# Graph attention layer on eight cores: a new opening, a new place for the adjacency looks, and a later issue of the second half's adjacency

## The chip, the cores and the metric

The kernel runs on the 8 cores of one Trainium2 chip. Each core works on one graph of the batch by itself, and no core talks to another. The metric is the device time of the slowest core in microseconds (us). Each core has five engines with instruction streams of their own: TensorE (PE, matmuls), VectorE (DVE), ScalarE (ACT), GpSimd (POOL) and SyncE (SP, which here only issues DMAs). They wait for each other through semaphores. An engine takes its instructions in the order of the program, so an instruction that waits holds up all that stand behind it on that engine.

## The reference

For each graph: N = 2048 nodes, D = 256 features, H = 4 heads of 64 features, and an adjacency matrix of zeros and ones.

```python
h = einsum('bnd,hde->bhne', x, W)
e_src = einsum('bhne,hte->bhtn', h, a_src); e_dst = the same with a_dst
weight[i, j] = leaky_relu(e_src[i] + e_dst[j], 0.01)     # where adj[i, j] == 1
weight = where(adj == 0, -1e9, weight)
out = relu(softmax(weight) @ h + bias) + h
out = layernorm_per_head(out) * gamma + beta
result = layernorm(x + out)
```

## The kernel before

**Tiling.** The 2048 rows of the result are split into two halves; half and head give eight units n = 0 to 7 (`ORDER`, four heads of half 0, then four of half 1). The 2048 neighbours j are split into four chunks q = 0 to 3 of 512. Softmax is done without the exponential of a matrix: an edge either lies above the kink of the leaky ReLU or below it, and in each case the exponential is a product of a row factor and a column factor. So for each unit and chunk the kernel needs two masks, `Gm` (edge and above) and `Lm` (edge and below), as operands of matmuls against features scaled by the column factors (`Xh`).

**Per unit n and chunk q.** ScalarE's `compare(n, q)` writes the comparison of scores into slot q of `Us` (four instructions, line 412); it needs the row scores of the unit, `sB`, in one of three slots, and slot q of `Us` free again, which is the wait on `gl_done` (`U_SLOTS` is 4). VectorE's `masks(n, q, w)` makes `Gm` and `Lm` of w chunks (lines 631 and 632), and raises `gl_done`. TensorE's `sums(n, q)` multiplies them with `Xh[h]` into PSUM. VectorE's `unit(n)` takes the finished unit out of PSUM (lines 647 to 663), `head_stats(n)` its mean and variance. For n from 1 on, VectorE's loop runs `masks(n, 0)`, `masks(n, 2)`, `unit(n - 1)`, `head_stats(n - 1)`, two chunks to a call. GpSimd makes `Xh` in `operands` (lines 333 to 335, three instructions for one of two factors): for head 0 in four groups counted by `x_prep0`, for heads 1 to 3 in two groups each, counted by `x_prep`, 1 to 6. Then GpSimd applies each head's normalisation and affine (`head_apply`).

**Guards.** `look(m)` ORs adjacency chunk m into `seen` (line 638, seven in all), `largest` takes the largest feature (line 715), `score_guard` and `edge_guard` turn these into a flag; with the flag set, a general slow path would run. Before, the looks stand in units 2 to 6, `largest(2, ...)` in unit 5 and `score_guard` in unit 6.

**Adjacency.** Chunks m = 0 to 3 (half 0) and 4 to 7 (half 1) come by `load_edges(m)` (line 325), DMAs that GpSimd issues, 512 KB each after a conversion from int32 to 8 bits. The first four are issued at the start, the other four between the operands of heads 1 and 2. `masks(4, 0)` needs chunks 4 and 5, `masks(4, 2)` needs 6 and 7.

**SP's queue.** After the input loads, SP waits for the column of scores (`rows_set`), writes it to DRAM, and reads it back broadcast to 128 partitions as `sB` of units 2, 3, ... (`load_scores(n)`, line 286; from n = 3 on it waits until the compares of unit n - 3 are done). Between these stand the two halves of x again for the residual (`xr`, line 296, 1 MB each). Each half of `xr` waited for adjacency chunk 5 or 7; `load_scores(4)` stood behind the first half, `load_scores(5)` behind the second.

**Opening.** The scores of units 0 and 1 aren't read back, but spread by matmuls of the score weights with x (`spread_scores`, eight matmuls of 512 columns each). VectorE's opening interleaves taking features out of PSUM (`take_features`, line 616), `masks(0, q, 1)`, taking the spread (`take_spread`, line 605) and the mean (`mean_first`, `mean_rest`).

Of the kernel before, what the change touches and what calls it, by code (L numbers as in the profile page):

```python
# [17 lines left out]
P = 128  # L18
# [21 lines left out]
OPERAND_ORDER = (0, 2, 1, 3)  # L40
# [39 lines left out]
def fast_pass(nc, flag, y_out, x, x_cols, adj_cols, w_rows, w_cols, a_cols, bias, gamma, beta, out):  # L80

# [23 lines left out]
    with ctx:  # L105
# [160 lines left out]
        def _(sp):  # L266
# [22 lines left out]
            load_scores(3)  # L289

            sp.wait_ge(h_full, TILES)
            sp.wait_ge(sB_full, 4)
            sp.wait_ge(x_summed, Q)
            for half in range(HALVES):
                sp.wait_ge(adj_in[2 * half + 5], 16)
                sp.dma_start(xr[:, half * HT:(half + 1) * HT, :], rows_of(x)[:, half * HT:(half + 1) * HT, :]
                             ).then_inc(xr_in[half], 16)
                load_scores(4 + half)
# [13 lines left out]
        def _(pool):  # L312
# [51 lines left out]
            for i, q in enumerate(OPERAND_ORDER):  # L364
# [23 lines left out]
        def _(act):  # L388
# [11 lines left out]
            def compare(n, q):  # L400
# [9 lines left out]
                wait(act, gl_done, k + 1 - U_SLOTS)  # L410
# [51 lines left out]
        def _(pe):  # L462
# [20 lines left out]

            def scores(q):
# [36 lines left out]
            pe.wait_ge(sB_set, 2)  # L521
            for c in range(2):
                spread_scores(1, c)
            pe.wait_ge(xtot_done, 1)
            pe.wait_ge(rows_set, 1)
# [4 lines left out]
            for i in range(12, TILES):  # L530
                project(i)
            pe.wait_ge(h_out, TILES)
            pe.wait_ge(hs_done, 1)

            def sums(n, q, tiles_of=range(HT)):

                h, k = ORDER[n][1], 4 * n + q
                pe.wait_ge(gl_done, k + 1)
                if n == 0:
                    pe.wait_ge(x_prep0, max(OPERAND_ORDER.index(i) for i in range(q + 1)) + 1)  # L540
                elif n < H and q % 2 == 0:
                    pe.wait_ge(x_prep, 2 * (h - 1) + q // 2 + 1)
# [4 lines left out]
                for t in tiles_of:  # L547
                    bank, base = 4 * (n % 2) + t // 2, t % 2 * 2 * PAIR
                    g, l = base, base + lower_at(n)
                    for c in range(4):  # L550
                        upper, lower = (m[:, k % MASK_SLOTS, t * P:(t + 1) * P, c] for m in (Gm, Lm))
                        v = Xh[h][:, 4 * q + c]
                        first = q == 0 and c == 0 and t % 2 == 0
                        final = q == Q - 1 and c == 3
# [12 lines left out]
                    if q == Q - 1:  # L567
# [18 lines left out]
        def _(dve):  # L586
# [35 lines left out]
            def masks(n, q, w=2):  # L622

                m, k = ORDER[n][0] * Q + q, 4 * n + q
# [4 lines left out]
                dve.wait_ge(u_done, k + w)  # L629
# [180 lines left out]
            take_features(11)  # L810
            masks(0, 1, 1)
# [15 lines left out]
            for n in range(1, UNITS):  # L827
                masks(n, 0)
                if 2 <= n <= 4:
                    look(n - 1)  # L830
                if n == 4:
                    look(4)
                if n == 5:
                    largest(2, HT, HT)
                    look(5)
                    look(6)
                if n == 6:
                    score_guard()
                    look(7)
# [5 lines left out]
                masks(n, 2)  # L845
                if n >= 2:
                    head_factors(n - 2)
# [54 lines left out]
def general_pass(nc, flag, stored, x, adj, w, a_src, a_dst, bias, gamma, beta, out):  # L902
# [11 lines left out]
    with ctx:  # L914
# [84 lines left out]
        block = ctx.enter_context(nc.Block())  # L999
# [263 lines left out]
```

## Time and profile before

| | us |
| --- | --- |
| median of 3 runs | 233.31 |
| runs | 232.42 to 234.33 |
| profiled execution, device time | 234.25 |
| its span, slowest core (core 1) | 232.5 |
| spans of the eight cores | 228.3 to 232.5 |

| engine, core 1 | busy us | share of the span |
| --- | --- | --- |
| PE, matmul | 188.6 | 81% |
| ACT | 185.5 | 80% |
| DVE | 181.3 | 78% |
| POOL | 139.5 | 60% |

The profile has a page for the slowest core, and the trace can be asked for the instructions of any core in order of time, for who waited for whom, and for each DMA from its issue to its landing. Times are us from the start of the core's span. No engine is busy all the time, so shares alone don't tell what bounds the kernel; the stages have different limits.

### The profile page before, as it was taken

What the parts mean: (1) busy time and instruction counts of PE and PEld (TensorE: products, weight loads), DVE (VectorE), ACT (ScalarE), POOL (GpSimd) and SP (SyncE); (2) the same over time, 40 slices, a digit from 0 to 9 for tenths busy, and PEclk for the clock granted to TensorE, in tenths of its full rate; (3) what the DMA queues carried; (4) which work ended last, traced back from release to release, by engine and by line L of the source; (5) the groups of instructions that cost most, each with busy time, mean ns of one, the idle gap of its engine ahead of it and who ended that gap; (6) DMA issues with size and microseconds to landing.
All of it is one profiled execution on the core that took longest, in us unless ns stands there. A gap on an engine that the chain in (4) does not pass through costs nothing.

```text
span 232.5 us, 8563 instructions; the slowest of 8 cores (228.3 to 232.5 us)
## 1 busy us (share of the span) xinstructions
PE 188.6 (81%) x3858; PEld 178.2 (77%) x3858; DVE 181.3 (78%) x379; ACT 185.5 (80%) x175; POOL 139.5 (60%) x114
## 2 busy tenths in 40 slices
PE   8999989759968886499999999999979877994000
PEld 8787755659958886499999999999979877994000
DVE  2122766999669990199999999999999999998940
ACT  2469988999999999981999999999999995034140
POOL 1040008899899998999999999801800680389200
PEclk9985888886886888568888888888889997999555
DMA  5979999330395749982900200000000000002223
GB/s 119 300 117 84 82 82 88 81 125 3 22 70 42 57 115 154 99 78 36 341 7 4 80 16 3 6 3 3 3 3 6 3 4 3 3 3 93 90 89 104
DMA packets 7962, 15.22 MB, mean 65 GB/s; under 512 B 624, under 2 KB 5488, under 8 KB 7920
## 3 DMA queue, kind: packets, MB, share of 16 engines
q0 software_dynamic: 1152, 4.19, 22.9%
q1 hardware_dynamic: 6624, 10.16, 15.3%
q8 instruction: 32, 0.52, 0.9%
q10 hardware_dynamic: 144, 0.26, 0.3%
q14 instruction: 10, 0.08, 0.1%
HBM read 25.04 MB, written 2.16 MB: 117 GB/s over the span
## 4 chain that ended last, share of the span: by engine, by line
DVE 45%; PE 29%; POOL 15%; issue 7%; ACT 1%; DVEq 0%; POOLq 0%
DVE Lm L632 11%; DVE Gm L631 9%; PE acc L500 6%; POOL Tt L333 5%; POOL Xh L335 5%; POOL Xh L334 5%; PE acc L565 3%; PE acc L563 3%; PE acc L481 3%; DVE seen L638 3%; PE acc L465 3%; PE acc L561 2%; PE acc L559 2%; DVE st L681 2%; PE acc L556 2%
## 5 line engine op out<-in xcount | busy, mean ns | idle before, releaser
L412 ACT ACTIVATE Us<-sB,dpos 128x1024 fp8e4<-128x1024 f32 x128 | 167.9, 1434 | 8.1 <-DVE Lm L632 5.2
L563 PE MATMUL acc<-Xh,Lm 128*128 128x65 f16 x1024 | 145.9, 206 | 5.6 <-issue 5.6
L565 PE MATMUL acc<-Xh,Lm 128*128 128x65 f16 x1024 | 145.7, 203 | 0.0
L563 PEld LDWEIGHTS acc<-Xh,Lm 128*128 128x128 fp8e4 x1024 | 106.1, 104 | 5.8 <-issue 5.8
L565 PEld LDWEIGHTS acc<-Xh,Lm 128*128 128x128 fp8e4 x1024 | 109.4, 107 | 0.0
L556 PE MATMUL acc<-Xh,Gm 128*128 128x130 f16 x512 | 75.1, 241 | 9.2 <-POOL Xh L335 4.6
L559 PE MATMUL acc<-Xh,Gm 128*128 128x65 f16 x512 | 70.9, 199 | 6.0 <-DVE Lm L632 6.0
L561 PE MATMUL acc<-Xh,Gm 128*128 128x65 f16 x512 | 70.9, 201 | 0.0
L556 PEld LDWEIGHTS acc<-Xh,Gm 128*128 128x128 fp8e4 x512 | 54.6, 107 | 10.0 <-issue 8.1
L559 PEld LDWEIGHTS acc<-Xh,Gm 128*128 128x128 fp8e4 x512 | 52.1, 102 | 6.7 <-DVE Lm L632 6.7
L561 PEld LDWEIGHTS acc<-Xh,Gm 128*128 128x128 fp8e4 x512 | 51.7, 101 | 0.0
L632 DVE SCALAR_TENSOR_TENSOR Lm<-Us,Mt 128x2048 uint32<-128x2048 uint32 (+1 forms) x18 | 46.7, 2596 | 0.0
L631 DVE TENSOR_TENSOR Gm<-Us,Mt 128x2048 uint32<-128x2048 uint32 (+1 forms) x18 | 41.4, 2299 | 2.7 <-ACT Us L412 2.5
L333 POOL TENSOR_TENSOR Tt<-hx,Bx 128x520 f32<-128x520 f32 (+1 forms) x20 | 28.4, 1422 | 22.1 <-DVE hx L616 20.9
L342 POOL TENSOR_TENSOR xT<-xT,betaB 128x512 f32<-128x512 f32 x8 | 11.3, 1412 | 36.0 <-DVE rs L690 35.9
L335 POOL TENSOR_TENSOR Xh<-Tt,Xh 128x520 f16<-128x520 f32 (+1 forms) x20 | 26.7, 1336 | 1.7
L334 POOL TENSOR_SCALAR Xh<-Tt 128x520 f16<-128x520 f32 (+1 forms) x20 | 21.2, 1059 | 1.8
L500 PE MATMUL acc<-We,xT 128*128 128x264 f32 (+1 forms) x64 | 20.3, 486 | 0.0
L500 PEld LDWEIGHTS acc<-We,xT 128*128 128x128 f32 x64 | 15.6, 248 | 3.3
L647 DVE TENSOR_TENSOR low<-acc,rowf 128x520 f32<-128x520 f32 (+1 forms) x9 | 5.5, 609 | 12.7 <-PE acc L568 12.7
L358 POOL TENSOR_TENSOR xT<-xT,hx 128x512 f32<-128x512 f32 x7 | 14.0, 2000 | 0.5
L616 DVE COPY hx<-acc 128x256 f32<-128x256 f32 x16 | 6.7, 422 | 9.1 <-PE acc L500 9.0
(117 smaller groups left out, 205.7 us busy)
## 6 DMA issues: line engine op xcount, KB each, us to landing
Mt<-adj_cols POOLq DMA_DIRECT2D x8, 512.0 KB, 17.2
sB<-score_rows SPq DMA_DIRECT2D x6, 512.0 KB, 7.8
xT<-x_cols SPq DMA_DIRECT2D x4, 512.0 KB, 8.3
xT<-x SPq DMA_DIRECT2D x2, 1024.0 KB, 8.9
out<-xT SPq DMA_DIRECT2D x1, 1024.0 KB, 4.5
out<-xT SPq DMA_DIRECT2D x1, 512.0 KB, 3.0
out<-xT SPq DMA_DIRECT2D x1, 384.0 KB, 3.1
wc<-w_cols ACTq DMA_DIRECT2D x1, 256.0 KB, 3.1
```

What stands on the lines that cost most here:

```text
L333: chain(G.tensor_tensor(t, hx[:, ts, h, :], factors, ALU.mult))
L334: chain(G.tensor_scalar(hi, t, 1.0, 0.0, ALU.mult, ALU.add))
L335: return G.tensor_tensor(lo, t, hi, ALU.subtract)
L412: last = nc.scalar.activation(Us[:, q, :, c], sB[:, n % SCORE_ROWS, :], ACT.Relu, bias=dpos[:, h, 4 * q + c:4 * q + c + 1], scale=BIG, sat ...
L500: last = nc.tensor.matmul(acc[:, i % 4, 0:cols], xT[:, t // 4, kb, t % 4 * P:(t % 4 + 1) * P], We[:, kb, 0:cols], start=(kb == 0), stop=(k ...
L556: nc.tensor.matmul(acc[:, bank, g:g + PAIR], upper, v[:, 0:PAIR], start=first, stop=False, skip_group_check=True)
L559: nc.tensor.matmul(acc[:, bank, g:g + E1], upper, v[:, 0:E1], start=first, stop=False, skip_group_check=True)
L561: nc.tensor.matmul(acc[:, bank, g:g + E1], upper, v[:, E1:PAIR], start=False, stop=False, skip_group_check=True)
L563: nc.tensor.matmul(acc[:, bank, l:l + E1], lower, v[:, PAIR:PAIR + E1], start=False, stop=False, skip_group_check=True)
L565: last = nc.tensor.matmul(acc[:, bank, l:l + E1], lower, v[:, PAIR + E1:2 * PAIR], start=False, stop=final, skip_group_check=True)
L631: V.tensor_tensor(words(Gm, slot, w), u, edge_words(m, w), ALU.bitwise_and)
L632: V.scalar_tensor_tensor(words(Lm, slot, w), u, 0xFFFFFFFF, edge_words(m, w), ALU.bitwise_xor, ALU.bitwise_and).then_inc(gl_done, w)
```

## The change

1. `spread_rows` takes the place of `spread_scores` for head 1: the scores already stand transposed in `rowsS`, and a column of the identity, broadcast as weights, spreads a row of 128 scores; eight matmuls of 128 columns. TensorE projects the last four feature tiles right behind it, and the mean (`mean_full`) comes after them.
2. Unit 0 takes its chunks in the order 0, 2, 1, 3 (`FIRST_ORDER`) in `masks` and `sums`, as GpSimd already did in `operands`. VectorE's opening becomes: spread, masks of chunk 2, four feature tiles, masks of chunk 1, mean, masks of chunk 3. Since slot 1 of `Us` is masked third, `compare(1, 1)` waits for `gl_done` 3 where it waited for 2. The wait on `hs_done` moves to the last chunk of unit 0.
3. The looks: `look(1)` stands in unit 1, `largest(2, ...)`, `score_guard` and `look(2)` to `look(4)` in unit 2, after `masks(2, 2)`; `look(5)` to `look(7)` and `edge_guard` stay in units 4 to 6.
4. The second half's adjacency chunks are issued before the groups of heads 2 and 3: chunk 4 after `x_prep` 2, chunk 5 after 3, chunk 6 after 4, chunk 7 after 5. Before, it was chunk 4 ahead of `x_prep` 1, and chunk 7 after `x_prep` 3.
5. SP reads the first half of `xr` as soon as x's columns are used, then `load_scores(3)` and `load_scores(4)`, waits for chunk 7, and issues the second half of `xr` and `load_scores(5)`.
6. The general pass's block gets `no_gpsimd_drain=True`.

```diff
-            load_scores(3)
-
             sp.wait_ge(h_full, TILES)
-            sp.wait_ge(sB_full, 4)
+            sp.wait_ge(sB_full, 2)
             sp.wait_ge(x_summed, Q)
-            for half in range(HALVES):
-                sp.wait_ge(adj_in[2 * half + 5], 16)
+            def load_rows(half):
                 sp.dma_start(xr[:, half * HT:(half + 1) * HT, :], rows_of(x)[:, half * HT:(half + 1) * HT, :]
                              ).then_inc(xr_in[half], 16)
-                load_scores(4 + half)
+            load_rows(0)
+            load_scores(3)
+            load_scores(4)
+            sp.wait_ge(adj_in[7], 16)
+            load_rows(1)
+            load_scores(5)
             for n in range(6, UNITS):
                 load_scores(n)
...
             for h in range(1, H):
                 for g in range(2):
-                    if h < 3:
-                        load_edges(2 + 2 * h + g)
+                    if h > 1:
+                        load_edges(2 * h + g)
                     chain(operands(h, 0, 8 * g, 8))
...
-                wait(act, gl_done, k + 1 - U_SLOTS)
+                wait(act, gl_done, 3 if k == 5 else k + 1 - U_SLOTS)
...
+            def spread_rows(h, c):
+                for t in range(4 * c, 4 * c + 4):
+                    row = 2 * TILES * h + t
+                    last = nc.tensor.matmul(acc[:, SPREAD + c, t % 4 * P:(t % 4 + 1) * P], ident[:, row:row + 1].to_broadcast([P, P]),
+                                            rowsS[:], start=True, stop=True)
+                last.then_inc(sB_full, 1)
...
             take_features(11)
+            take_spread(1)
+            masks(0, 2, 1)
+            for i in range(12, TILES):
+                take_features(i)
             masks(0, 1, 1)
-            take_spread(1)
-            take_features(12)
             mean_first()
-            take_features(13)
-            mean_rest(0)
-            take_features(14)
-            mean_rest(1)
-            take_features(15)
-            masks(0, 2, 1)
+            for i in range(2):
+                mean_rest(i)
             masks(0, 3, 1)
...
             for n in range(1, UNITS):
                 masks(n, 0)
-                if 2 <= n <= 4:
-                    look(n - 1)
-                if n == 4:
-                    look(4)
-                if n == 5:
-                    largest(2, HT, HT)
-                    look(5)
-                    look(6)
+                if 4 <= n <= 6:
+                    look(n + 1)
                 if n == 6:
-                    score_guard()
-                    look(7)
                     edge_guard()
...
                 masks(n, 2)
+                if n == 1:
+                    look(1)
+                if n == 2:
+                    largest(2, HT, HT)
+                    score_guard()
+                    for m in range(2, 5):
+                        look(m)
                 if n >= 2:
                     head_factors(n - 2)
                 unit(n - 1)
...
-        block = ctx.enter_context(nc.Block())
+        block = ctx.enter_context(nc.Block(no_gpsimd_drain=True))
```

## Rows read from the trace of the kernel before

**Rows 1.** Head of the page: span of the slowest core, spans of all.
```profile
span 232.5 us, 8563 instructions; the slowest of 8 cores (228.3 to 232.5 us)
```

**Rows 2.** Timeline of ScalarE, core 1: start us, us, instruction, count, [idle before <-releaser].
```profile
39.41 41.64 ACT L412 ACTIVATE Us<-sB,dpos 128x1024 fp8e4<-128x1024 f32 x32 [0.92 <-DVE sB L605]
...
109.83 21.11 ACT L412 ACTIVATE Us<-sB,dpos 128x1024 fp8e4<-128x1024 f32 x16 [5.21 <-DVE Lm L632]
...
130.99 21.16 ACT L412 ACTIVATE Us<-sB,dpos 128x1024 fp8e4<-128x1024 f32 x16
...
173.59 21.07 ACT L412 ACTIVATE Us<-sB,dpos 128x1024 fp8e4<-128x1024 f32 x16
```

**Rows 3.** Timeline of VectorE, core 1, units 1 to 3 and the end.
```profile
67.55 0.70 DVE L647 TENSOR_TENSOR low<-acc,rowf 128x520 f32<-128x520 f32 x1 [1.79 <-PE acc L568]
...
81.33 3.11 DVE L631 TENSOR_TENSOR Gm<-Us,Mt 128x2048 uint32<-128x2048 uint32 x1
...
97.78 0.70 DVE L647 TENSOR_TENSOR low<-acc,rowf 128x520 f32<-128x520 f32 x1 [10.16 <-PE acc L568]
...
104.20 2.38 DVE L631 TENSOR_TENSOR Gm<-Us,Mt 128x2048 uint32<-128x2048 uint32 x1
...
152.26 2.27 DVE L715 TENSOR_REDUCE guard<-hx 128x1 f32<-128x2048 f32 x1
...
172.10 0.15 DVE L741 TENSOR_TENSOR guard<-mmb 128x4 f32<-128x4 f32 x1
...
196.72 2.29 DVE L631 TENSOR_TENSOR Gm<-Us,Mt 128x2048 uint32<-128x2048 uint32 x1
```

**Rows 4.** Waits of TensorE, core 1: us in total, times, longest.
```profile
PE acc L563 <- issue: 5.6, 1, 5.6
```

**Rows 5.** Looks, from the view of tile Mt: count, ns min/median/max.
```profile
L638 DVE TENSOR_TENSOR seen<-seen,Mt x6: 1208/1658/2299, 109.7 to 173.1; 128x1024 uint32<-128x1024 uint32 x6
```

**Rows 6.** Timeline of the opening, core 1: masks of chunk 1, spread of head 1.
```profile
34.27 4.38 PE L481 MATMUL acc<-xT,We 128*128 128x512 f32 x8
...
34.83 1.22 DVE L631 TENSOR_TENSOR Gm<-Us,Mt 128x1024 uint32<-128x1024 uint32 x1
...
35.96 1.64 DVE L632 SCALAR_TENSOR_TENSOR Lm<-Us,Mt 128x1024 uint32<-128x1024 uint32 x1
```

**Rows 7.** Costliest groups of the page: taking feature tiles; count | busy us, mean ns | idle.
```profile
L616 DVE COPY hx<-acc 128x256 f32<-128x256 f32 x16 | 6.7, 422 | 9.1 <-PE acc L500 9.0
```

**Rows 8.** DMA issues, core 1, at 13.8 us: adjacency chunk 2, us to landing.
```profile
Mt<-adj_cols POOLq DMA_DIRECT2D x1, 512.0 KB, 24.6
```

**Rows 9.** Timeline of GpSimd, core 1, last instructions of `x_prep` 4 and 5.
```profile
98.33 1.15 POOL L335 TENSOR_TENSOR Xh<-Tt,Xh 128x520 f16<-128x520 f32 x1
...
104.53 3.05 POOL L335 TENSOR_TENSOR Xh<-Tt,Xh 128x520 f16<-128x520 f32 x1
```

**Rows 10.** Timeline of GpSimd, core 7: first and last instruction of the group of `x_prep` 5.
```profile
99.03 3.12 POOL L333 TENSOR_TENSOR Tt<-hx,Bx 128x520 f32<-128x520 f32 x1
...
112.69 1.13 POOL L335 TENSOR_TENSOR Xh<-Tt,Xh 128x520 f16<-128x520 f32 x1
```

**Rows 11.** Timeline of VectorE, core 7: last instructions of `masks(3, 0)` and `masks(3, 2)`.
```profile
101.15 3.15 DVE L632 SCALAR_TENSOR_TENSOR Lm<-Us,Mt 128x2048 uint32<-128x2048 uint32 x1
...
108.95 3.16 DVE L632 SCALAR_TENSOR_TENSOR Lm<-Us,Mt 128x2048 uint32<-128x2048 uint32 x1
```

**Rows 12.** DMA issues, core 1, 71 to 81 us: one adjacency chunk, us to landing.
```profile
Mt<-adj_cols POOLq DMA_DIRECT2D x1, 512.0 KB, 10.3
```

**Rows 13.** Timeline of SP, core 1: second half of `xr`, then `load_scores(5)` and on.
```profile
108.50 0.38 SPq L296 DMA_DIRECT2D xT<-x  x1
108.93 22.35 SPq L286 DMA_DIRECT2D sB<-score_rows  x3
```

**Rows 14.** DMA issues, core 1, at 108.9 us: `load_scores(5)`, us to landing.
```profile
sB<-score_rows SPq DMA_DIRECT2D x1, 512.0 KB, 7.5
```

**Rows 15.** DMA issues, core 1, at 226 us: the last store, us to landing.
```profile
out<-xT SPq DMA_DIRECT2D x1, 128.0 KB, 3.7
```

More of the change, by code:

```diff
@@ L39 @@
 FEATURE_ORDER = list(range(8, 16)) + list(range(8))
-OPERAND_ORDER = (0, 2, 1, 3)
+FIRST_ORDER = (0, 2, 1, 3)
 MASK_SLOTS = 6
@@ L363, in _ @@
             pool.wait_ge(bx_done, 1)
-            for i, q in enumerate(OPERAND_ORDER):
+            for i, q in enumerate(FIRST_ORDER):
                 pool.wait_ge(h_out, FEATURE_ORDER.index(4 * q + 3) + 1)
@@ L521, in _ @@
             pe.wait_ge(sB_set, 2)
+            pe.wait_ge(rows_set, 1)
             for c in range(2):
-                spread_scores(1, c)
+                spread_rows(1, c)
+            for i in range(12, TILES):
+                project(i)
             pe.wait_ge(xtot_done, 1)
-            pe.wait_ge(rows_set, 1)
             for kb in range(KB):
@@ L529, in _, with sums @@
             last.then_inc(mean_full, 1)
-            for i in range(12, TILES):
-                project(i)
             pe.wait_ge(h_out, TILES)
-            pe.wait_ge(hs_done, 1)
-            def sums(n, q, tiles_of=range(HT)):
-                h, k = ORDER[n][1], 4 * n + q
+            def sums(n, i, tiles_of=range(HT)):
+                h, k = ORDER[n][1], 4 * n + i
+                q = FIRST_ORDER[i] if n == 0 else i
                 pe.wait_ge(gl_done, k + 1)
                 if n == 0:
-                    pe.wait_ge(x_prep0, max(OPERAND_ORDER.index(i) for i in range(q + 1)) + 1)
-                elif n < H and q % 2 == 0:
+                    pe.wait_ge(x_prep0, i + 1)
+                if (n, i) == (0, Q - 1):
+                    pe.wait_ge(hs_done, 1)
+                if 0 < n < H and q % 2 == 0:
                     pe.wait_ge(x_prep, 2 * (h - 1) + q // 2 + 1)
@@ L552, in sums @@
                         v = Xh[h][:, 4 * q + c]
-                        first = q == 0 and c == 0 and t % 2 == 0
-                        final = q == Q - 1 and c == 3
+                        first = i == 0 and c == 0 and t % 2 == 0
+                        final = i == Q - 1 and c == 3
                         if wide(n):
@@ L566, in sums @@
                                                 stop=final, skip_group_check=True)
-                    if q == Q - 1:
+                    if i == Q - 1:
                         last = nc.tensor.matmul(acc[:, bank, g:g + E1], ones[:], hs[:, h, :], start=False, stop=True,
@@ L622, in masks @@
             def masks(n, q, w=2):
-                m, k = ORDER[n][0] * Q + q, 4 * n + q
+                m, k = ORDER[n][0] * Q + q, 4 * n + (FIRST_ORDER.index(q) if n == 0 else q)
                 slot = k % MASK_SLOTS
@@ L628, in masks @@
                 wait(dve, used, 2 * (k + w - 1 - MASK_SLOTS) + 2)
-                dve.wait_ge(u_done, k + w)
+                dve.wait_ge(u_done, 4 * n + q + w)
                 u = words(Us, q, w)
@@ L810, in _ @@
             take_features(11)
+            take_spread(1)
+            masks(0, 2, 1)
+            for i in range(12, TILES):
+                take_features(i)
             masks(0, 1, 1)
-            take_spread(1)
-            take_features(12)
             mean_first()
-            take_features(13)
-            mean_rest(0)
-            take_features(14)
-            mean_rest(1)
-            take_features(15)
-            masks(0, 2, 1)
+            for i in range(2):
+                mean_rest(i)
             masks(0, 3, 1)
```

## The prediction

> **What bounds the kernel now.** I read the span and the spread over the cores first [rows 1], then ScalarE's timeline, then VectorE's, then what VectorE waited for, and last GpSimd, SP and the DMAs. ScalarE sets the pace. From 39.41 its compares of units 1 and 2 run for 41.64 us without a pause, that is 5.2 us for a chunk, and from 130.99 to 194.66 (173.59 + 21.07) they fill the time almost whole [rows 2]. Between lies one hole: the compares of unit 4 start at 109.83, after a wait of 5.21 us on VectorE's `Lm` [rows 2]. They need a slot of `Us` that `masks(3, 0)` frees, and this comes late because VectorE waited 10.16 us, up to 97.78, for TensorE's unit 1 [rows 3]. TensorE in turn had stood 5.6 us with nothing to wait for that the profile shows [rows 4]. At the end VectorE is late: ScalarE's last compare is done at 194.66, but `masks(7, 2)` starts at 196.72 [rows 2, 3], since looks and guards stand in VectorE's units 3 to 6. From there to the end it is 35.8 us (232.5 - 196.72). So there are two places where time could be won: the hole in ScalarE before unit 4, and the 2.1 us at the end. The cores differ by 4.2 us [rows 1]; on core 7 `masks(3, 0)` was done at 104.30 (101.15 + 3.15) [rows 11], against about 109.8 on core 1.
>
> **The opening.** The old spread takes TensorE 4.38 us for eight matmuls of 512 columns [rows 6]. The new one has a quarter of the columns: 1.1 us if columns set it, 4.38 if each matmul costs what it did. I take 2, since weights have to be loaded for each. So the spread ends near 36.5, up to 38.7. It isn't what VectorE waits for: the masks of chunk 2 come next, and that adjacency chunk lands at about 38.3 (issued near 13.7, 24.6 us to landing) [rows 8]. Masks of one chunk take 2.8 us (34.83 to 35.96 + 1.64) [rows 6], so they end at 41.1; four feature tiles at 0.42 [rows 7] end at 42.8, the masks of chunk 1 at 45.6. The second compare of unit 1 now waits for these. Before, it began at 44.6 (39.41 + 5.2). ScalarE thus loses 1.0 us here, between 0.5 (tiles taken at once) and 2 (the long spread). TensorE can start unit 0 some 2.5 us earlier, as features are complete at 42.8 rather than 45.3, where the first mask matmul stood; but VectorE takes unit 0 only after `masks(1, 2)`, which waits for ScalarE. That lead is therefore worth nothing. `look(1)` costs 1.66 us [rows 5] and falls on the 1.79 us that VectorE waited for unit 0 [rows 3]; with that cover gone it would cost its 1.66. The mean's move and the later `hs_done` lie beside TensorE's wait for operands: nothing.
>
> **Unit 2.** The masks of its second pair start at 81.33 [rows 3] plus 0.8 of the lost 1.0 (there was a little slack): 82.1. They took 6.3 us up to the wait (97.78 - 10.16 - 81.33) [rows 3]: 88.4. Then come `largest` 2.27, `score_guard` (ten small instructions of at most 0.15 [rows 3], partly overlapping: 1.0, between 0.5 and 1.5), and three looks at 1.2 to 2.3 us each [rows 5]: I take 2.0, as GpSimd is busy beside them. That ends at 97.7, between 94.8 and 99.1. Chunk 4, which `look(4)` reads, is issued near 82 and lands 10.3 us later [rows 12], in time. So TensorE's unit 1 is ready earlier than VectorE, even if its 5.6 us of standing came again; the hole of 10.16 us is not closed but filled with looks. `unit(1)` and its statistics take 6.4 us (97.78 to 104.20), `masks(3, 0)` 5.6 to ScalarE's restart at 109.83 [rows 2, 3]: ScalarE's unit 4 restarts at T = 97.7 + 6.4 + 5.6 = 109.7, as before on core 1, and later than on the quick cores.
>
> **What the end gains.** After T VectorE sheds three looks, `largest` and `score_guard`, 5.0 + 2.3 + 1.0 = 8.3 us. It is late by 2.1 us only, and then ScalarE sets the end again: the gain is 2.1, with 0 if other work of VectorE stays late, and no more than 2.1 since ScalarE has no hole left. ScalarE needs 84.8 us from its restart (109.83 to 194.66) [rows 2], so without anything else `masks(7, 2)` starts at 194.5 and the span is 194.5 + 35.8 = 230.3, a gain of 2.2. The last block's drain: the last store is issued near 226 and lands 3.7 us later [rows 15], so at most 3 us stand behind it; GpSimd can drain while SP still waits for the stores, so I take 0, and the gain lies between 0 and 3.
>
> **The later adjacency.** Here I see a new wait. `load_scores(5)` stands in SP's queue behind the wait for chunk 7 and behind `load_rows(1)`, and ScalarE's unit 5 can't start without it; `load_scores(6)` and (7) queue behind it too. Before, it was issued at 108.93 and landed 7.5 us later, 14.6 us before unit 5 began at 130.99 [rows 2, 13, 14]. Now chunk 7 is issued after `x_prep` 5. GpSimd's operands are slow beside masks: the same instruction takes 1.15 us alone and 3.05 us beside them [rows 9]. On core 1 `x_prep` 4 was done at 99.5 and `x_prep` 5 at 107.6 [rows 9], because much of it ran while VectorE worked on PSUM. Now three looks hold GpSimd up in the groups of `x_prep` 3 and 4. One or two instructions lose up to 1.9 us each, and 0.8 is won by the issues that GpSimd no longer makes in head 1: `x_prep` 4 falls at 101.5 to 103.3, the issue of chunk 6 costs near 1 us, and the group of `x_prep` 5 begins just as `masks(3, 0)` does (104.1). Core 7 shows that case: its group began at 99.03 and ended at 113.82 (112.69 + 1.13), 9.5 us after `masks(3, 0)` [rows 10, 11]. Less the look between the masks there (1.7) and the half microsecond of lead, `x_prep` 5 comes at T + 7.4. With 0.3 to the issue, 10.3 to landing [rows 12], 0.4 for `load_rows(1)` (108.50 to 108.93) [rows 13] and 7.5 for the scores [rows 14], unit 5's scores land at T + 25.9. ScalarE wants them at T + 21.2 (130.99 - 109.83) [rows 2]. It stands 4.7 us, between 2.5 (GpSimd 2 us ahead) and 6.5.
>
> GpSimd's slowness has a rule in the Trainium skill (SBUF — State Buffer, "Who interferes with whom"): a VectorE instruction with two SBUF inputs and a GpSimd instruction that reads SBUF block each other whole, one after the other. By that rule four of the group's six instructions go beside the four mask instructions and the last two run alone, which puts `x_prep` 5 some 0.5 us earlier than core 7's rows do, and the stall at 4.2. Rows and rule agree in kind, and the sum goes by the rows.
>
> **Sum.** On the profiled execution's span: 232.5 - 2.2 + 4.7 = 235.0, so 2.5 us more; around the span lie 1.75 us (234.25 device time). The profiled execution is 0.9 above the median of the runs, 233.31, so the change of +2.6 (2.5, rounded up for the cores whose score loads are slower) is put on the median: 235.9 us.
>
> **Rivals.**
> (a) *No stall at the scores.* If `x_prep` 5 comes by T + 2.7 or sooner, as on core 1 where it came 2 us before T [rows 9], `load_scores(5)` lands in time. Then only the 2.2 us of gain stand: 231.1, down to 229.8 with quick looks (T 1.3 earlier). This is the other side, and it decides at chunk 7's landing, T + 13.3. For it: GpSimd makes no issue in head 1. Against: the looks sit just where GpSimd had run alone. 0.27.
> (b) *The opening carries through.* If TensorE's earlier start brought `masks(3, 0)` forward by 2.5 us more, the time would be 228.6 without the stall. Against: ScalarE and the looks stand between. 0.06.
> (c) *Looks moved, nothing else.* The 2.1 us at the end stay, as VectorE stays late, and half of the stall comes: 233.3, no change. 0.07.
> (d) *A longer stall.* Looks at 2.3 us, the long spread, and `load_scores(5)` slowed by x's rows on all cores: 238 or more. 0.08.
>
> The forecast itself, a stall of 2.5 to 6.5 us, has 0.52 and its own range is 233.6 to 237.8.
>
> **Chances.** A measurement of this kernel tells about 1% from no change, so faster is below 231.0 and slower above 235.6. Faster: (b) and 0.19 of (a), 0.25. Slower: (d) and 0.30 of the forecast, which straddles the bound, 0.38. The rest, 0.37, is within 1%. The range reaches from 229.8, rival (a)'s low end, to 238.
>
> **What would show it.** After: ScalarE's row of 16 compares of unit 5 has an idle time of 2.5 to 6.5 us before it, put down to the DMA of `score_rows`; SP's second `xr` issue stands near 127 rather than 108.5; ScalarE's restart of unit 4 stays near 109.7; VectorE waits for ScalarE before `masks(7, 2)`; the second compare of unit 1 starts near 45.6. The forecast is wrong if chunk 7 lands before about 121, or if `masks(3, 0)` is done long before 108.

## The result and the profile after

The changed kernel takes 235.88 us, the median of four runs, beside 232.87 us for the kernel before, the median of four: slower, by 3.0 us or 1.3%. The ratio on record is 1.0171, 95% interval 1.0129 to 1.0213; like all ratios below, it is estimated from fast runs alone and need not equal the quotient of the medians. The profiled execution took 235.35 us, and its slowest core is core 1 again.

The head of its page and, among the costliest groups, the row of ScalarE's compares (count | busy us, mean ns | idle before them, and what ended most of it):

```profile
span 233.6 us, 8579 instructions; the slowest of 8 cores (227.3 to 233.6 us)
...
L417 ACT ACTIVATE Us<-sB,dpos 128x1024 fp8e4<-128x1024 f32 x128 | 167.7, 1460 | 15.4 <-DMA sB<-score_rows 7.8
```

The view of waits (us in total, times, longest) shows that those 7.8 us are one wait:

```profile
ACT Us L417 <- DMA sB<-score_rows: 7.8, 1, 7.8
```

So ScalarE waits for something new. Its timeline on core 1 (start, us, instruction, count, [idle before <-releaser]) is to be laid beside [rows 2]:

```profile
31.60 46.81 ACT L417 ACTIVATE Us<-sB,dpos 128x1024 fp8e4<-128x1024 f32 x36
...
106.11 20.91 ACT L417 ACTIVATE Us<-sB,dpos 128x1024 fp8e4<-128x1024 f32 x16 [5.06 <-DVE Lm L647]
...
134.94 21.10 ACT L417 ACTIVATE Us<-sB,dpos 128x1024 fp8e4<-128x1024 f32 x16 [7.79 <-DMA sB<-score_rows]
156.00 21.23 ACT L417 ACTIVATE Us<-sB,dpos 128x1024 fp8e4<-128x1024 f32 x16
177.19 21.08 ACT L417 ACTIVATE Us<-sB,dpos 128x1024 fp8e4<-128x1024 f32 x16
```

Units 1 and 2 end at 78.41 rather than 81.05. The hole before unit 4 is as long as before (5.06 against 5.21 us) but lies 3.7 us earlier. One thing besides the kernel differs between these two rows: the clock granted to TensorE, as a mean over the span and a share of full speed, was 0.797 on core 1 in the execution of before and is 0.898 here (0.768 to 0.806 and 0.883 to 0.898 over the eight cores). What that does to the comparison is taken up below, in the part on the prediction. Unit 5 stands 7.79 us for its scores, and units 6 and 7 follow without a pause. VectorE, beside [rows 3] and the opening [rows 6]:

```profile
35.59 1.23 DVE L646 TENSOR_TENSOR Gm<-Us,Mt 128x1024 uint32<-128x1024 uint32 x1 [0.67 <-DMA Mt<-adj_cols]
...
40.54 1.42 DVE L647 SCALAR_TENSOR_TENSOR Lm<-Us,Mt 128x1024 uint32<-128x1024 uint32 x1
...
79.06 2.29 DVE L646 TENSOR_TENSOR Gm<-Us,Mt 128x2048 uint32<-128x2048 uint32 x1 [1.82 <-PE acc L580]
...
84.34 2.27 DVE L730 TENSOR_REDUCE guard<-hx 128x1 f32<-128x2048 f32 x1
...
88.18 5.73 DVE L653 TENSOR_TENSOR seen<-seen,Mt 128x1024 uint32<-128x1024 uint32 x3
94.06 0.65 DVE L662 TENSOR_TENSOR low<-acc,rowf 128x520 f32<-128x520 f32 x1
...
198.41 2.29 DVE L646 TENSOR_TENSOR Gm<-Us,Mt 128x2048 uint32<-128x2048 uint32 x1 [1.26 <-ACT Us L417]
```

The 10.16 us in which VectorE stood before unit 1 [rows 3] are gone: `largest`, `score_guard` and three looks fill them, and TensorE is no longer waited for there. At the end VectorE now waits for ScalarE by 1.26 us, where it had been 2.1 us late [rows 2, 3]. Where unit 5's scores lose their time is seen on GpSimd (the last group of `x_prep` 5, then the issue of chunk 7) and on SP:

```profile
98.92 1.08 POOL L338 TENSOR_TENSOR Tt<-hx,Bx 128x520 f32<-128x520 f32 x1
100.10 0.63 POOL L339 TENSOR_SCALAR Xh<-Tt 128x520 f16<-128x520 f32 x1
100.81 3.06 POOL L340 TENSOR_TENSOR Xh<-Tt,Xh 128x520 f16<-128x520 f32 x1
103.94 3.00 POOL L338 TENSOR_TENSOR Tt<-hx,Bx 128x520 f32<-128x520 f32 x1
107.03 2.56 POOL L339 TENSOR_SCALAR Xh<-Tt 128x520 f16<-128x520 f32 x1
109.67 3.04 POOL L340 TENSOR_TENSOR Xh<-Tt,Xh 128x520 f16<-128x520 f32 x1
113.13 0.62 POOL L330 DMA_DIRECT2D Mt<-adj_cols  x1 [0.42 <-POOL Xh L340]
...
123.76 0.38 SPq L295 DMA_DIRECT2D xT<-x  x1
124.19 3.37 SPq L287 DMA_DIRECT2D sB<-score_rows  x3
```

and among the DMA issues of core 1 (KB each, us from issue to landing), in turn chunk 7 at 113.1 and, at 124.2, `load_scores(5)`:

```profile
Mt<-adj_cols POOLq DMA_DIRECT2D x1, 512.0 KB, 10.6
...
sB<-score_rows SPq DMA_DIRECT2D x1, 512.0 KB, 10.7
```

The chain is whole: `x_prep` 5 at 112.7, chunk 7 issued at 113.13, landed 10.6 us later, x's second half released at 123.76, the scores issued behind it at 124.19 and landed 10.7 us later, 134.9. Before, that issue stood at 108.93 [rows 13].

**Not every core.** Core 0 of the same execution, ScalarE and GpSimd's issue of chunk 7:

```profile
107.41 21.01 ACT L417 ACTIVATE Us<-sB,dpos 128x1024 fp8e4<-128x1024 f32 x16 [4.84 <-DVE Lm L647]
128.94 21.22 ACT L417 ACTIVATE Us<-sB,dpos 128x1024 fp8e4<-128x1024 f32 x16 [0.37 <-DMA sB<-score_rows]
...
111.36 0.62 POOL L330 DMA_DIRECT2D Mt<-adj_cols  x1 [0.42 <-POOL Xh L340]
```

By core, 0 to 7, the wait for `score_rows` is 0.4, 7.8, 0, 6.9, 5.0, 1.3, 5.6 and 0 us. The spans are 227.3 to 228.5 on cores 0, 2, 5, 7 and 230.6 to 233.6 on the others, and the slowest core sets the time. In the four runs the slowest core was 1, 2, 6 and 4.

### The profile page after: what moved, and what is told of

Its sections match the earlier page's. It is cut to its first block, busy times and chain, and to the rows that moved or that the text cites. A ratio compares the mean times of both kernels' runs of the same rounds, so it can differ in the third digit from the quotient of the medians.

```text
span 233.6 us, 8579 instructions; the slowest of 8 cores (227.3 to 233.6 us)
## 1 busy us (share of the span) xinstructions
PE 178.2 (76%) x3866; PEld 170.2 (73%) x3866; DVE 178.9 (77%) x379; ACT 184.9 (79%) x175; POOL 140.8 (60%) x114
## 3 DMA queue, kind: packets, MB, share of 16 engines
q1 hardware_dynamic: 6624, 10.16, 16.1%
## 4 chain that ended last, share of the span: by engine, by line
POOL 32%; ACT 27%; DVE 12%; PE 11%; DMA 9%; issue 4%; DVEq 0%; SPq 0%; POOLq 0%
ACT Us L417 27%; POOL Xh L340 11%; POOL Tt L338 11%; POOL Xh L339 10%; PE acc L513 5%; DMA sB<-score_rows 5%; DMA Mt<-adj_cols 5%; PE acc L470 3%; PE acc L502 2%; PE acc L486 2%; DVE Gm L646 1%; DVE Lm L647 1%; DVE st L710 1%; POOL Mt L330 1%; DVE hx L678 1%
## 5 line engine op out<-in xcount | busy, mean ns | idle before, releaser
L578 PE MATMUL acc<-Xh,Lm 128*128 128x65 f16 x1024 | 140.5, 199 | 5.5 <-issue 5.5
L580 PE MATMUL acc<-Xh,Lm 128*128 128x65 f16 x1024 | 140.4, 199 | 0.0
L580 PEld LDWEIGHTS acc<-Xh,Lm 128*128 128x128 fp8e4 x1024 | 104.4, 102 | 4.1 <-issue 4.1
L578 PEld LDWEIGHTS acc<-Xh,Lm 128*128 128x128 fp8e4 x1024 | 103.3, 101 | 1.9 <-issue 1.9
L571 PE MATMUL acc<-Xh,Gm 128*128 128x130 f16 x512 | 70.7, 228 | 20.0 <-issue 14.0
L571 PEld LDWEIGHTS acc<-Xh,Gm 128*128 128x128 fp8e4 x512 | 52.2, 102 | 21.4 <-issue 20.0
L646 DVE TENSOR_TENSOR Gm<-Us,Mt 128x2048 uint32<-128x2048 uint32 (+1 forms) x18 | 39.1, 2175 | 22.2 <-ACT Us L417 19.7
L574 PEld LDWEIGHTS acc<-Xh,Gm 128*128 128x128 fp8e4 x512 | 51.4, 100 | 5.6 <-DVE Lm L647 5.6
L576 PEld LDWEIGHTS acc<-Xh,Gm 128*128 128x128 fp8e4 x512 | 50.9, 99 | 0.0
L340 POOL TENSOR_TENSOR Xh<-Tt,Xh 128x520 f16<-128x520 f32 (+1 forms) x20 | 28.9, 1447 | 1.7
L339 POOL TENSOR_SCALAR Xh<-Tt 128x520 f16<-128x520 f32 (+1 forms) x20 | 26.7, 1336 | 1.8
L513 PE MATMUL acc<-We,xT 128*128 128x264 f32 (+1 forms) x64 | 17.7, 438 | 0.0
L513 PEld LDWEIGHTS acc<-We,xT 128*128 128x128 f32 x64 | 13.8, 222 | 2.6
L583 PE MATMUL acc<-hs,ones 128*128 128x65 bf16 x64 | 12.5, 196 | 0.0
L363 POOL TENSOR_TENSOR xT<-xT,hx 128x512 f32<-128x512 f32 x7 | 12.1, 1731 | 0.5
L330 POOL DMA_DIRECT2D Mt<-adj_cols x8 | 4.8, 598 | 11.0 <-DMA xT<-x_cols 9.7
## 6 DMA issues: line engine op xcount, KB each, us to landing
xT<-x SPq DMA_DIRECT2D x2, 1024.0 KB, 10.7
```

The source lines that it names most:

```text
L339: chain(G.tensor_scalar(hi, t, 1.0, 0.0, ALU.mult, ALU.add))
L340: return G.tensor_tensor(lo, t, hi, ALU.subtract)
L513: last = nc.tensor.matmul(acc[:, i % 4, 0:cols], xT[:, t // 4, kb, t % 4 * P:(t % 4 + 1) * P], We[:, kb, 0:cols], start=(kb == 0), stop=(k ...
L571: nc.tensor.matmul(acc[:, bank, g:g + PAIR], upper, v[:, 0:PAIR], start=first, stop=False, skip_group_check=True)
L574: nc.tensor.matmul(acc[:, bank, g:g + E1], upper, v[:, 0:E1], start=first, stop=False, skip_group_check=True)
L576: nc.tensor.matmul(acc[:, bank, g:g + E1], upper, v[:, E1:PAIR], start=False, stop=False, skip_group_check=True)
```

## The experiments

All ratios are to the kernel before on the same chip, with 95% intervals. Runs 1 to 4 shared one chip, a0 and 5 to 7 a second, and 8 and 9 a third.

**The changed kernel again** (no edit).

> The changed kernel itself, once more, as the reference of the runs beside it. As on record: 235 to 236.5 us, ratio to the kernel before 1.013 to 1.021; ScalarE waits 5 us or more for the scores of unit 5 on at least one core.

Measured 236.43 us, 1.0213 [1.0131, 1.0295]; cores 1, 3, 4 and 7 wait 5.03, 4.14, 4.91 and 4.38 us for `score_rows`. The loss repeats. Some cores have it both times (1, 3 and 4), but the slowest core is another: core 7 in the profiled execution, then 5, 2 and 1.

**1. Unit 5's scores first.** `load_scores(5)` goes ahead of the wait for chunk 7.

```diff
             load_scores(4)
+            load_scores(5)
             sp.wait_ge(adj_in[7], 16)
             load_rows(1)
-            load_scores(5)
```

> The changed kernel with one line moved: the load of unit 5's scores is issued ahead of SP's wait for adjacency chunk 7, not behind it and behind x's second half. My theory is that this queue position costs the slowest core its whole stall (7.8 us of ScalarE on core 1 of the changed kernel, 0 to 6.9 on the others): then the compares of unit 5 follow those of unit 4 with no wait on score_rows on any core, all spans come near 227.5 us (the changed kernel's unstalled cores have 227.3 to 227.6), and the time is 229.5 us, 228.8 to 230.5, below the kernel before (232.9). Rival A, that the wait at the scores only hides a later one (chunk 6 or 7 for the second masks of unit 4, or operands of head 3 late for TensorE): the stall moves to VectorE or TensorE and the time stays above 233. Rival B, that the slow cores are slow as such: spans stay spread from 227 to 233.

Measured 229.96 us, 0.9917 [0.9887, 0.9947]. Core 1's ScalarE:

```profile
107.52 20.96 ACT L417 ACTIVATE Us<-sB,dpos 128x1024 fp8e4<-128x1024 f32 x16 [4.81 <-DVE Lm L647]
128.53 21.11 ACT L417 ACTIVATE Us<-sB,dpos 128x1024 fp8e4<-128x1024 f32 x16
```

Unit 5 follows on unit 4, and no core waits for `score_rows`. One line's place is the whole loss, and without it the rest of the change is slightly faster than the kernel before (0.8%).

**2. Scores behind the wait, ahead of x.** This parts the two delays in SP's queue: the wait for chunk 7 stays, the queueing behind `load_rows(1)` goes.

```diff
             sp.wait_ge(adj_in[7], 16)
-            load_rows(1)
             load_scores(5)
+            load_rows(1)
```

> The changed kernel with the load of unit 5's scores still behind SP's wait for adjacency chunk 7, but ahead of the 1 MB of x's second half. This splits the stall into its two parts. On core 1 of the changed kernel chunk 7 was there at 123.7 us, ScalarE wanted the scores at 127.1, and they landed 10.7 us after their issue. Loaded alone, a row of scores landed in 4.3 to 5.4 us in the kernel before. My theory, that the wait for chunk 7 and the queueing behind x share the stall: the scores land near 128.5, the stall on the slowest core is 1 to 3 us, the time 230.5 to 232.5. Rival, the wait for chunk 7 alone makes the stall: it stays at 5 us or more and the time at 234 or more. Rival, x's rows alone make it: no stall at all, the time as with the scores loaded first, 229.5.

Measured 231.77 us, 0.9992 [0.9960, 1.0024]. Core 1:

```profile
128.96 21.05 ACT L417 ACTIVATE Us<-sB,dpos 128x1024 fp8e4<-128x1024 f32 x16 [2.74 <-DMA sB<-score_rows]
...
121.89 0.32 SPq L287 DMA_DIRECT2D sB<-score_rows  x1
```

Cores 1, 3, 4 and 6 wait 2.1 to 2.7 us, the others not at all. So both delays carry the stall: the 1 MB of x ahead of the scores costs 4 to 5 us of time (a ratio of 0.9992 against 1.0171 and 1.0213, from other sets of runs), the wait for chunk 7 about 2 more (229.96 against 231.77). The scores took 7.0 us to land here, longer than the 4.3 to 5.4 us expected of a load by itself.

**3. The adjacency at its old places**, all else changed.

```diff
-                    if h > 1:
-                        load_edges(2 * h + g)
+                    if h < 3:
+                        load_edges(2 + 2 * h + g)
```

> The changed kernel with the second half's adjacency chunks issued where the kernel before issued them: ahead of both groups of head 1 and both of head 2, so that chunk 7 is issued after x_prep 3 (near 88 us) rather than after x_prep 5 (111 to 113). SP's order stays the new one. My theory: chunk 7 lands near 100, x's second half and unit 5's scores are read by 112, ScalarE has no stall at unit 5, and the time is 229.5 to 231; GpSimd's first two groups end 1 to 2 us later for the two issues, which costs nothing as VectorE reaches unit 1 after its looks at 94 anyway. Rival, that the early chunks bring back TensorE's standing for instructions in unit 1 (5.6 us on core 1 before) and this costs time: 232 or more, with VectorE waiting for TensorE's unit 1 beyond the looks.

Measured 230.37 us, 0.9945 [0.9911, 0.9980]. Core 1:

```profile
129.45 21.22 ACT L417 ACTIVATE Us<-sB,dpos 128x1024 fp8e4<-128x1024 f32 x16
...
100.93 0.38 SPq L295 DMA_DIRECT2D xT<-x  x1
```

The wait is gone with SP's order untouched, because SP is past chunk 7's wait 23 us sooner. Moving the adjacency brought nothing that its old places lack: 230.37 and 229.96 lie within each other's intervals.

**4. The kernel before without the drain.**

```diff
-        block = ctx.enter_context(nc.Block())
+        block = ctx.enter_context(nc.Block(no_gpsimd_drain=True))
```

> The kernel before with nothing but the last block's drain of GpSimd left out. My theory, that the drain lies beside SP's wait for the last store: same time as before, 232.9 within 0.5 us, and the same 3 us between the landing of the last store and the end of the span. Rival, that the drain stands behind the stores: 1 to 3 us less.

Measured 232.46 us, 1.0017 [0.9982, 1.0053]: nothing.

**5. The kernel before with the new opening alone** (short spread, chunk order, the mean behind the features; looks, adjacency, SP's order and drain as before).

> The kernel before with nothing but the new opening: spread of head 1 from the transposed scores, chunks of unit 0 in the order 0, 2, 1, 3, the mean behind the features. Looks, adjacency issues and SP's order as before. My theory, that the opening is worth nothing since ScalarE sets the pace until unit 3 and VectorE's late unit 1 sets the restart of unit 4: TensorE's first mask matmul comes 2 to 4 us earlier, the second compare of unit 1 starts within 1 us of before (44.6), and the time is 232.2 within 1 us. Rival, that the opening is what made the changed kernel's restart of unit 4 come at 106 to 107.5 rather than my 109.7: ScalarE ends unit 2 by 1 to 2.5 us earlier and the time is 230.5 or less.

Measured 232.19 us, 1.0027 [0.9998, 1.0056]: nothing either. Core 1's ScalarE, units 1 to 2, 4 and 6:

```profile
43.21 36.50 ACT L413 ACTIVATE Us<-sB,dpos 128x1024 fp8e4<-128x1024 f32 x28 [1.60 <-DVE Lm L643]
...
103.31 21.12 ACT L413 ACTIVATE Us<-sB,dpos 128x1024 fp8e4<-128x1024 f32 x16 [0.97 <-DVE Lm L643]
...
146.77 21.18 ACT L413 ACTIVATE Us<-sB,dpos 128x1024 fp8e4<-128x1024 f32 x16 [0.89 <-DVE Lm L643]
```

A wait of 1.60 us stands at the second compare of unit 1, where the kernel before had 0.92 us at the first [rows 2]; six of the eight cores have it, at 0.9 to 1.6 us. Unit 4 restarts at 102.5 to 107.9 over the cores, at granted clocks of 0.891 to 0.915.

**6. The kernel before with the looks moved alone.**

```diff
-                if 2 <= n <= 4:
-                    look(n - 1)
-                if n == 4:
-                    look(4)
-                if n == 5:
-                    largest(2, HT, HT)
-                    look(5)
-                    look(6)
+                if 4 <= n <= 6:
+                    look(n + 1)
                 if n == 6:
-                    score_guard()
-                    look(7)
                     edge_guard()
...
+                if n == 1:
+                    look(1)
+                if n == 2:
+                    largest(2, HT, HT)
+                    score_guard()
+                    for m in range(2, 5):
+                        look(m)
```

> The kernel before with nothing but the looks, the largest feature and the score guard in units 1 and 2. My theory, that the looks in unit 2 fill the time that VectorE waited for TensorE's unit 1, so that the restart of unit 4 stays at 108 to 110 on every core, and that VectorE is no longer late at the end, which is worth 2 us on the slowest core and costs the quick ones: spans 228.5 to 230.5 on all cores, time 231 us, 230.3 to 232. Rival, that the looks cost their 9 us in unit 2 on top of TensorE's late unit 1: restart at 113 or later, time 235 or more. Unit 5's scores are still loaded behind chunk 7, which is issued after x_prep 3 as before, so no wait on them is expected.

Measured 230.46 us, 0.9961 [0.9920, 1.0002]: at most a little, and not clear of nothing. Core 1:

```profile
109.01 21.09 ACT L412 ACTIVATE Us<-sB,dpos 128x1024 fp8e4<-128x1024 f32 x16 [4.88 <-DVE Lm L632]
130.13 21.25 ACT L412 ACTIVATE Us<-sB,dpos 128x1024 fp8e4<-128x1024 f32 x16
151.43 21.19 ACT L412 ACTIVATE Us<-sB,dpos 128x1024 fp8e4<-128x1024 f32 x16
```

From unit 4 on ScalarE has no pause, so VectorE's lateness at the end is gone. But the hole before unit 4 is now there on all cores, 3.8 to 5.6 us, where it was 1.2 to 5.2 in the profiled execution of the kernel before, and at most 1.1 us on the four cores of run 4 whose clock, 0.880 to 0.901, is like the one here (0.885 to 0.908). So what the looks save at the end they cost before unit 4.

**7. The changed kernel with the looks at their old places** (the reverse of 6).

> The changed kernel with looks, largest feature and score guard back in units 2 to 6. It tells what the looks in unit 2 cost. My theory: without them VectorE takes unit 1 as soon as TensorE has it, near 89, masks(3, 0) is done by 101 and the hole of 5 us in ScalarE before unit 4 is gone; chunk 7 is still issued after x_prep 5, so ScalarE stands at unit 5 for its scores again, 3 to 7 us on the slowest core; and at the end VectorE is late by 3 us again (masks(7, 2) starts 3 us behind ScalarE's last compare). Time 230.5 to 233. Rival, that the looks aren't what makes the hole (TensorE's unit 1 comes late without them too): restart of unit 4 stays at 106 or later and the time at 235 or more.

Measured 235.32 us, 1.0199 [1.0119, 1.0278]: the expectation of 230.5 to 233 fell. Core 4, the slowest:

```profile
101.94 20.93 ACT L417 ACTIVATE Us<-sB,dpos 128x1024 fp8e4<-128x1024 f32 x16
...
134.60 21.04 ACT L417 ACTIVATE Us<-sB,dpos 128x1024 fp8e4<-128x1024 f32 x16 [11.60 <-DMA sB<-score_rows]
...
111.77 0.62 POOL L330 DMA_DIRECT2D Mt<-adj_cols  x1 [0.42 <-POOL Xh L340]
```

The hole is gone, and unit 4 restarts 4 us earlier; yet unit 5 starts where it did (134.60 against 134.94 on the slowest core of the changed kernel), since the wait grows to 11.60 us by as much. The means over the eight cores say the same: unit 4 restarts at 102.0 against 106.8, unit 5 starts at 130.9 against 131.2. The expectation had priced the stall as a length. It is a date, set by GpSimd, the adjacency and SP's queue, and ScalarE's earlier arrival doesn't move it.

**8. Both: old looks, unit 5's scores first.**

> The changed kernel with two of its steps undone: the looks, the largest feature and score_guard where the kernel before has them, and unit 5's scores issued ahead of the wait for chunk 7. Theory (the stall at unit 5 is one of issue order; VectorE then has the whole of its later looks back and sets the end): ScalarE restarts unit 4 at 101 to 103 with no hole over 1 us, as in the run with the old looks alone, no wait on score_rows on any core, unit 5 at 122 to 125, and ScalarE waits for VectorE's masks by 1 to 4 us in units 5 to 7, so that of the 4 to 5 us that the hole gives back only 1 to 3 arrive: slowest span 225 to 227.5, time 227.5 to 229.5 us against 229.96 with the new looks. Rival 1 (VectorE has room enough at the end): no wait over 1 us, span 223 to 224.5, about 226 us. Rival 2 (chunk 7's adjacency, requested by POOL, becomes the wait in unit 5's masks, because ScalarE is now there 4 us earlier): VectorE waits for adj_in before masks(5, 2), span 228 or more, 230 us or more.

Measured 233.16 us where the kernel before took 233.95: 0.9959 [0.9931, 0.9988]. Core 0, the slowest:

```profile
104.73 21.02 ACT L417 ACTIVATE Us<-sB,dpos 128x1024 fp8e4<-128x1024 f32 x16 [2.04 <-DVE Lm L647]
125.80 21.15 ACT L417 ACTIVATE Us<-sB,dpos 128x1024 fp8e4<-128x1024 f32 x16
147.99 21.29 ACT L417 ACTIVATE Us<-sB,dpos 128x1024 fp8e4<-128x1024 f32 x16 [0.91 <-DVE Lm L647]
```

and TensorE's waits on core 0 from 60 to 100 us:

```profile
PE acc L571 <- issue: 10.4, 3, 4.0
```

Of the theory the wait for VectorE in unit 6 is there, on six of the cores at 0.4 to 2.3 us; the time isn't. On core 0 TensorE stood 10.4 us with nothing to wait for that the profile shows, VectorE waited for it before unit 1, and unit 4 came at 104.73 rather than 101 to 103. TensorE stood so on every core, though, for 5.7 to 10.4 us, and on core 6, which ends at 227.1, for 9.6; so this doesn't set core 0 apart. The granted clock does: cores 0, 1, 4 and 5 had 0.795 to 0.806 and spans of 229.8 to 230.5, the other four 0.885 to 0.902 and spans of 226.4 to 228.8, three of them within the 225 to 227.5 expected. The expectation had been worked out from executions at 0.89 to 0.92, and this chip gave the kernel before, too, only 0.80 to 0.85 (means over the cores). So the missed time doesn't speak against the theory, and doesn't show it either.

**9. Scores first, the looks spread** over the places where VectorE waited: `largest` ahead of `masks(1, 2)`, `look(1)` behind it, `look(2)` between the masks of unit 2, `look(3)` and `score_guard` behind them, `look(5)` and `look(6)` in units 4 and 5, the rest in unit 6.

```diff
+                if n == 1:
+                    largest(2, HT, HT)
+                if n == 2:
+                    look(2)
-                if 4 <= n <= 6:
+                if 4 <= n <= 5:
                     look(n + 1)
                 if n == 6:
+                    look(4)
+                    look(7)
                     edge_guard()
...
                 if n == 2:
-                    largest(2, HT, HT)
+                    look(3)
                     score_guard()
-                    for m in range(2, 5):
-                        look(m)
```

> The changed kernel with unit 5's scores issued ahead of the wait for chunk 7 and the looks spread to places where VectorE waited for ScalarE or TensorE: the largest feature ahead of masks(1, 2), one look behind masks(1, 2), one between the masks of unit 2, look(3) and score_guard behind them, one look in each of units 4 and 5, the rest in unit 6. Theory (VectorE's work has to fit both before unit 4 and before the end): restart of unit 4 at 102 to 104 with a hole of 0 to 2 us, no wait on score_rows, waits for VectorE at the end under 1 us, slowest span 223 to 225, time 225 to 227.5 us, 1 to 3 us faster than the old looks with scores first. Rival (the operands of head 1 or TensorE's sums, not the looks, hold unit 4): the hole stays at 4 to 5 us, span 227 to 228.5, time as with the new looks, 229.5 to 230.5 us.

Measured 230.79 us beside 233.95, 0.9857 [0.9799, 0.9915]: faster than the kernel before and the changed one. It is the lowest ratio here, but its interval overlaps that of run 1 (0.9887 to 0.9947), which was taken on another chip at a higher clock; so it isn't shown that spreading the looks beats run 1. Core 3, the slowest, ScalarE and VectorE's unit 3:

```profile
104.96 20.93 ACT L417 ACTIVATE Us<-sB,dpos 128x1024 fp8e4<-128x1024 f32 x16 [0.81 <-DVE Lm L647]
125.94 21.11 ACT L417 ACTIVATE Us<-sB,dpos 128x1024 fp8e4<-128x1024 f32 x16
149.39 21.25 ACT L417 ACTIVATE Us<-sB,dpos 128x1024 fp8e4<-128x1024 f32 x16 [2.21 <-DVE Lm L647]
...
136.55 0.70 DVE L662 TENSOR_TENSOR low<-acc,rowf 128x520 f32<-128x520 f32 x1 [4.44 <-PE acc L583]
```

The hole shrinks to 0.81 us, as the theory has it (0 to 2.6 over the cores), and core 2 reaches a span of 224.1. But the slowest span is 228.5, above the 225 expected: VectorE waits 4.44 us for TensorE's unit 3 and is then late in unit 6. Whether this limit can be moved too wasn't tried.

## Why the prediction came out

The time is the one predicted, and in part by luck. The main step held: SP's second `xr` issue moved from 108.5 to 123.76, unit 5's compares wait on the DMA of `score_rows`, and the wait goes with the issue order (run 1), goes with the adjacency's place (run 3) and shrinks with half of the order undone (run 2). But two terms of the sum were mis-sized and nearly cancel. On core 1's span, from the rows above: T, the restart of unit 4, -3.7 us (109.83 to 106.11), predicted 0; from there to `masks(7, 2)` without the stall -2.4 (86.9 to 84.5), predicted -2.2; the stall +7.8, predicted +4.7; behind `masks(7, 2)` -0.6 (35.8 to 35.2), predicted 0. That makes +1.1 (232.5 to 233.6), where the forecast had +2.5. Between the medians it is +3.0, because the profiled execution of before was above its median and the one of after below it.

**Two executions at two clocks.** The terms of that sum are not the change's alone, since core 1 had a granted clock of 0.797 before and 0.898 after. Run 4 lets the two be told apart: it is the kernel before but for the drain, which is worth nothing, and in its profiled execution cores 0, 1, 6 and 7 had 0.880 to 0.901, the others 0.784 to 0.801. The old spread, eight matmuls, takes TensorE 3.60 us on the first four and 4.37 to 4.38 on the others. Core 1's ScalarE, and VectorE's first masks of the second pair of unit 2 and of unit 7:

```profile
31.11 46.81 ACT L412 ACTIVATE Us<-sB,dpos 128x1024 fp8e4<-128x1024 f32 x36
...
101.72 20.92 ACT L412 ACTIVATE Us<-sB,dpos 128x1024 fp8e4<-128x1024 f32 x16 [1.11 <-DVE Lm L632]
...
78.23 3.11 DVE L631 TENSOR_TENSOR Gm<-Us,Mt 128x2048 uint32<-128x2048 uint32 x1
...
190.58 2.29 DVE L631 TENSOR_TENSOR Gm<-Us,Mt 128x2048 uint32<-128x2048 uint32 x1
```

At the higher clock the kernel before ends units 1 and 2 at 77.9 to 79.2 on these four cores and restarts unit 4 at 101.6 to 102.2, after a hole of at most 1.1 us; at the end VectorE is 2.9 to 3.4 us late. The changed kernel, at 0.883 to 0.898, restarts unit 4 at 105.3 to 107.7. So beside cores of a like clock the change makes T later, by 3 to 6 us, as the looks of unit 2 hold it (in run 7, with the old looks and at 0.891 to 0.916, T is 101.3 to 102.6 again), and not 3.7 us earlier. From T to the end of the span it takes 119.8 us on cores 2 and 7, which don't stall, against 125.1 to 126.2 on the four, and the spans are alike, 227.3 and 227.5 against 226.9 to 227.8: what is lost before T comes back at the end. The forecast had read T "as before" and a gain of 2.2 off core 1 of an execution at the lower clock; beside these cores it was short in both, and the two nearly cancel. Four cores of one execution are few (with the opening alone changed, run 5, T is 102.5 to 107.9), so these amounts are rough. The loss itself isn't the clock's doing: in run a0 both kernels ran at 0.88 to 0.91 (means over the cores), and the ratio of 1.0213 there has an interval that holds the 1.0171 above.

- **The opening: 1 us lost on five cores, nothing on three.** The spread took 1.95 us (2 predicted), but for sixteen matmuls in the trace, half of the old one's columns, where the forecast had eight and a quarter. The step that failed is "that adjacency chunk lands at about 38.3", taken from one landing time of the kernel before [rows 8]: VectorE began chunk 2's masks at 35.59, and at 34.6 to 36.9 on the others. With that the masks of chunk 1 were done at 41.96 rather than 45.6, and ScalarE's second compare of unit 1 met no wait on cores 1, 3 and 6, and 0.9 to 1.75 us on the five others, where the loss of 1.0 us thus came. That units 1 and 2 ended 2.6 us earlier on core 1 goes with the clock: with the old opening they end at 77.92 on core 1 of run 4. In time the opening is worth nothing (run 5), as the forecast's own doubt about the lead had it.
- **Unit 2: right in kind, 3.6 us early.** The hole is filled with looks and not closed, as predicted, on all cores. T came at 106.1, not 109.7: 3.0 of it since the masks of the second pair started at 79.06 instead of 82.1, 0.6 from the rest. These 3.0 aren't the change's, as the kernel before starts the same masks at 78.23 at the higher clock. The terms themselves held: three looks 5.73 (6.0 predicted), `unit(1)` 6.4.
- **The end: right in kind.** VectorE waits for ScalarE there. Run 6 shows what moving the looks is worth alone, 0.4% and not clear of nothing, for their price before unit 4 stands against it.
- **The drain: right**, 0 (run 4).
- **`x_prep` 5: right.** T + 6.6 against T + 7.4 (the forecast's own 9.5, 1.7 and 0.5 give 7.3). Four of the group's instructions stretch from 0.63 to 1.15 us up to 2.56 to 3.06, and each ends 0.5 to 1.0 us behind the end of a mask instruction (102.86, 106.01, 109.09, 111.72 on VectorE; 103.87, 106.94, 109.59, 112.71 on GpSimd), which is about what it takes alone. That is the exclusive lock of the Trainium skill (SBUF — State Buffer, "Who interferes with whom"), and this trace agrees with it. The forecast's own estimate by that rule was T + 6.9.
- **Chunk 7's landing: right** on core 1, 10.6 (10.3 predicted).
- **The scores' landing: the term that was mis-sized.** "7.5 for the scores" [rows 14] became 10.7. With T + 6.6 instead of + 7.4, and 10.6, 0.4 and 10.7, the scores land at T + 28.8, wanted at T + 21.0: 7.8. These 3.2 us are more than the 3.1 by which the stall was short; what the other steps were off by (-0.8, +0.3, +0.1 and +0.2) cancels but for 0.2. The old row too was of a load behind x's rows, so one landing was taken for all. The trace of before already had a second such load: `load_scores(4)`, behind the first half of x, took 17.5 us on core 1 and 7.9 to 19.4 over the cores:

```profile
sB<-score_rows SPq DMA_DIRECT2D x1, 512.0 KB, 17.5
```

- **Rivals.** (a), no stall, is what cores 2 and 7 did, and its deciding point held: chunk 7 landed at T + 12.1 on core 7 (no wait), T + 13.4 on core 0 (0.37 us), T + 17.7 on core 1 (7.8 us); the forecast had put the deciding point at T + 13.3. Its own sign against itself, chunk 7 before about 121, came on cores 0, 2, 5 and 7 (119.7 to 120.9), whose stalls were 0 to 1.3 us. The rival failed because all eight cores would have to be early at once. (b) and (c) did not come about; the longer stall of (d) came, but its time did not, since T was earlier.

The cores that were early at T are among the late ones at unit 5. On core 1 `masks(3, 0)` began at 100.42 and caught four GpSimd instructions, as on cores 3 and 6; on core 0 it began at 101.77, three were caught, and chunk 7 was issued 1.8 us earlier (111.36 against 113.13), though ScalarE restarted 1.3 us later. Here an early VectorE makes GpSimd later. Core 4 (107.23, issue at 111.19, wait 4.99) shows that this isn't all: its chunk landed in 9.9 us and core 7's in 8.1, and what makes the landings differ between cores stays open.

## What to carry to other kernels

Before an issue is moved later, follow every wait on what it loads, on all queues: here the adjacency itself was in time for VectorE, and what came late was an unrelated load standing behind it in SP's queue. A load whose data start the pacing engine belongs ahead of any wait that it doesn't need, and ahead of larger transfers. And a stall that is set by a date, not by a length, swallows every gain made ahead of it (run 7), so it is to be taken away first and other changes measured after. Before two profiles are laid side by side, look at the granted clock of both: with the old opening, units 1 and 2 end at 77.9 to 79.2 us on run 4's cores at 0.880 to 0.901 and at 79.7 to 81.7 on those at 0.784 to 0.801.

## What wasn't expected of the hardware

The same 512 KB of scores, issued behind 1 MB of x, landed after 6.4 us on core 7, 7.7 on core 0, 10.7 on core 1 and 11.8 on core 4; chunk 7 took 8.1 to 11.1 us over the cores of one execution. Which cores come last changes from run to run, so the core that sets the time pays near the upper end: a landing read from one core is one value of a range, and a sum for the time of eight cores needs its upper end.

Within one execution, the cores of a chip can be granted different clocks, and the longer spans went with the lower clock: in run 8 the four cores at 0.885 to 0.902 ended at 226.4 to 228.8, the four at 0.795 to 0.806 at 229.8 to 230.5, with the same program.
